# Unit matrix loaded first, and the turned tiles of the causal attention copied by ScalarE

## What was changed

The load of the unit matrix moves from the end of ScalarE's setup loads to their front, and TensorE waits for it at its first turn and no longer at its first instruction. In the core stage the copies of the "z" and "ln" turns go from VectorE to ScalarE. ScalarE makes them after the exponential of an even group n, for the turns that TensorE issues while it attends to groups n - 5 and n - 4; the last ones follow the last exponential. VectorE, which no longer sees those turns, waits for TensorE's turn of a z tile before it writes that tile again.

```diff
 def pe_program(t, k):
-    t.wait_ge(k.d_ident, 16)
     for b in range(NB):
...
             for j in [tt - 2] if 2 <= tt < NT - 1 else [NT - 3, NT - 2, NT - 1] if tt == NT - 1 else []:
+                if j == 0:
+                    t.wait_ge(k.d_ident, 16)
...
 def act_setup(s, k):
     w, cst = k.wts, k.cst
+    s.dma_start(out=k.ident, in_=cst["ident"][:, :]).then_inc(k.d_ident, 16)
     for dst, src in [
...
         s.dma_start(out=dst, in_=src).then_inc(k.d_setup, 16)
-    s.dma_start(out=k.ident, in_=k.cst["ident"][:, :]).then_inc(k.d_ident, 16)
...
+def act_place_turned(s, k, c, b, kind, n):
+    if kind == "ln":
+        act_place_normed(s, k, c, 3 * b + 2, n, core_turned(k, kind, n))
+    else:
+        s.copy(k.z_turned[n % 2], core_turned(k, kind, n))._wait_ge(k.cz, 16 * b + n + 1).then_inc(*c.on(k.cz_ev))
+
+def turns_in(n):
+    return [turn_before(i) for m in (n - 1, n) for i in tiles_from(m) if turn_before(i)]
...
 def act_attn_core(s, k, c, b):
...
         s.activation(out=k.p_core[n % 6], in_=core_buffer(k, "scores", n), func=AF.Exp, scale=0.125)._wait_ge(
             k.cs, CORE_GROUPS * b + n + 1).then_inc(*c.on(k.ce))
+        if n >= 4 and n % 2 == 0:
+            for turn in turns_in(n - 4):
+                act_place_turned(s, k, c, b, *turn)
...
+    for n in range(CORE_GROUPS - 4, CORE_GROUPS + 1, 2):
+        for turn in turns_in(n):
+            act_place_turned(s, k, c, b, *turn)
     rstd(NH - 1, 1)
+    act_place_turned(s, k, c, b, "z", 15)
...
 def dve_attn_core(v, k, c, b):
...
-        if turn_before(i):
-            place_turned(*turn_before(i))
+        if p == 0 and d >= 2:
+            v.wait_ge(k.cz, 16 * b + 2 * (d - 2) + side + 1)
         fixup(i)
...
-    place_turned("z", 15)
     norm_stats(14)
```

More of the change, by code:

```diff
@@ L1541, in norm @@
         dve_ln_apply(v, k, c, L, o)
[L1543 to L1549, removed]
     def between(d, p):
```

## The computation

```python
x = x + 0.5 * ffn(layernorm(x))     # top-4-of-16 router, then full softmax attention of 4 heads of 64
x = x + attn(layernorm(x))          # the causal attention, below
x = x + 0.5 * ffn(layernorm(x))     # the same ffn with the same weights

def attn(x):                        # T = 2048, H = 8, hd = 64
    q = rotary(rmsnorm((x @ Wq.T).reshape(B, T, 2 * H, hd)))
    k = rotary(rmsnorm((x @ Wk.T).reshape(B, T, 2 * H, hd)))
    v = (x @ Wv.T).reshape(B, T, H, 2 * hd)
    a = softmax(causal(q @ k / 8)).reshape(B, H, 2, T, T)
    out = (a[:, :, 0] - lam * a[:, :, 1]) @ v
    return (layernorm(out) * (1 - LAMBDA_INIT)).reshape(B, T, C) @ Wproj.T
```

## The kernel as it stood

| | |
|---|---|
| time, median of 3 runs | 1874.51 us (1871.64 to 1909.32) |
| profiled execution | 1868.16 us; span of its slowest core 1866.6 us, of all cores 1856.1 to 1866.6 us |
| TensorE busy | 1654.4 us, 89% |
| ScalarE busy | 1320.3 us, 71% |
| VectorE busy | 1221.4 us, 65% |
| GpSimd busy | 470.4 us, 25% |
| mean granted TensorE clock | 0.975 to 0.979 on the eight cores |

### Its profile

The page is one execution under the profiler, slowest core; times in us unless marked ns, Lnnn a source line. Parts: engine busy times, 40 slices in busy tenths (PEclk is TensorE's granted clock), DMA queues, the critical chain, the costliest instruction groups (busy, mean ns, idle before and its releaser), DMA issues.

```text
span 1866.6 us, 55506 instructions; the slowest of 8 cores (1856.1 to 1866.6 us)
## 1 busy us (share of the span) xinstructions
PE 1654.4 (89%) x22680; PEld 1142.4 (61%) x22788; DVE 1221.4 (65%) x2733; ACT 1320.3 (71%) x1628; POOL 470.4 (25%) x619
## 2 busy tenths in 40 slices
PE   4898899998899999898869788999989999989886
PEld 1365655446778888466645665445567788865664
DVE  5576677775577777556776366777746777775333
ACT  2349956668888887239941997666798888831897
POOL 2123100002336667301101110000132566651000
PEclk9999999999999999999989999999999999999999
DMA  8213303215100000212324211011340000002022
GB/s 204 34 68 61 50 17 137 93 58 167 30 25 14 14 14 3 47 47 104 137 80 91 64 48 30 35 46 57 120 100 14 14 16 23 2 13 35 25 81 81
DMA packets 45097, 107.24 MB, mean 57 GB/s; under 512 B 9444, under 2 KB 10484, under 8 KB 44856
## 3 DMA queue, kind: packets, MB, share of 16 engines
q0 software_dynamic: 29680, 77.93, 15.4%
q1 hardware_dynamic: 13926, 25.45, 3.8%
q10 hardware_dynamic: 1250, 0.31, 0.1%
HBM read 80.80 MB, written 39.91 MB: 65 GB/s over the span
## 4 chain that ended last, share of the span: by engine, by line
PE 60%; ACT 27%; DVE 6%; issue 3%; DMA 2%; ACTq 0%; POOL 0%; DVEq 0%; POOLq 0%
PE ps L792 18%; PE ps L922 11%; ACT reg_a L1078 9%; ACT scr L1078 7%; PE ps L895 6%; PE ps L875 5%; ACT scr L1161 4%; PE ps L528 4%; ACT pt L1078 3%; PE ps L665 3%; PE ps L649 3%; PE ps L652 3%; ACT qk_strm L1161 2%; PE ps L559 2%; PE ps L710 1%
## 5 line engine op out<-in xcount | busy, mean ns | idle before, releaser
L1161 ACT ACTIVATE scr<-ps 128x1024 bf16<-128x1024 f32 x364 | 356.7, 1042 | 60.2 <-PE ps L895 58.4
L710 PE MATMUL ps<-qk_strm 64*128 64x128 bf16 x4096 | 195.6, 220 | 73.3 <-ACT reg_a L1078 34.5
L1078 ACT ACTIVATE reg_a<-ps 128x1024 bf16<-128x1024 f32 x256 | 237.6, 1110 | 5.1 <-PE ps L710 4.7
L922 PE MATMUL ps<-big_b,scr 128*128 128x129 bf16 x2912 | 227.9, 222 | 10.2 <-DVE zstrip L1499 5.8
L792 PE MATMUL ps<-big_b,reg_a 128*128 128x512 bf16 x994 | 222.1, 381 | 1.8 <-issue 0.2
L710 PEld LDWEIGHTS ps<-qk_strm 64*128 64x128 bf16 x4096 | 124.0, 95 | 138.5 <-issue 125.2
L1161 ACT ACTIVATE qk_strm<-ps 128x1024 bf16<-128x1024 f32 x180 | 181.9, 1046 | 26.9 <-PE ps L895 25.9
L922 PEld LDWEIGHTS ps<-big_b,scr 128*128 128x128 bf16 x2912 | 177.2, 98 | 31.7 <-issue 13.3
L1078 ACT ACTIVATE scr<-ps 128x1024 bf16<-128x1024 f32 x172 | 167.6, 1071 | 4.0 <-PE ps L710 2.3
L792 PEld LDWEIGHTS ps<-big_b,reg_a 128*128 128x128 bf16 x1024 | 99.2, 98 | 115.4 <-issue 2.5
L1780 POOL TENSOR_TENSOR scr<-scr,tri_bf 128x256 bf16<-128x256 bf16 x172 | 116.2, 680 | 197.1 <-ACT scr L1161 197.1
(11 more groups left out here) (198 smaller groups left out, 3125.9 us busy)
## 6 DMA issues: line engine op xcount, KB each, us to landing
x_res<-x POOLq DMA_DIRECT2D x32, 512.0 KB, 10.5
y<-x_res POOLq DMA_DIRECT2D x32, 512.0 KB, 3.4
vhat_d<-vprod SPq DMA_DIRECT2D x32, 258.0 KB, 2.5
qhat_d<-zstrip SPq DMA_DIRECT2D x32, 256.0 KB, 2.3
qk_strm<-qhat_d SPq DMA_DIRECT2D x28, 256.0 KB, 2.9
big_b<-vhat_d POOLq DMA_DIRECT2D x4, 1032.0 KB, 7.4
big_b<-attn_wvT POOLq DMA_DIRECT2D x8, 512.0 KB, 4.2
wselg<-attn_wpT POOLq DMA_DIRECT2D x2, 2048.0 KB, 19.2
```

Of the source, the lines that this page charges most:

```text
L710: i = t.matmul(pw[:, hi * 512 + j * 128:hi * 512 + (j + 1) * 128], k.ksel[hi * 64:(hi + 1) * 64, hp * S + kt * 128:hp * S + (kt + 1) * 128 ...
L922: i = t.matmul(k.pb[m % 2][:, hi * 129:(hi + 1) * 129], k.p_core[n % 6][:, c0:c0 + 128], k.values(kt)[:, p * 129:(p + 1) * 129], start=(kt ...
L1078: s.activation(out=k.p_ffn[ci][n % 6], in_=ffn_buffer(k, "scores", n), func=AF.Exp, scale=0.125)._wait_ge(k.fs, FFN_GROUPS * f + n + 1).th ...
L1161: s.activation(out=k.p_core[n % 6], in_=core_buffer(k, "scores", n), func=AF.Exp, scale=0.125)._wait_ge(k.cs, CORE_GROUPS * b + n + 1).the ...
```

## Expected

TensorE was taken to bound the start (once the unit matrix arrives) and the core stage, VectorE the stage's end. 1874.5 - 11 (start) - 4 (both sequences, 2 x (4 - 2 - 4)) gave about 1859 us, range 1847 to 1869 us.

## Measured

New time over old: 0.9962, so close to no change.

| | before | after |
|---|---|---|
| time, median of 20 runs each | 1871.9 us (1869.02 to 1955.18) | 1867.47 us (1863.44 to 2035.81) |
| ratio, 95% interval | | 0.9962 (0.9952 to 0.9973) |
| spans of the eight cores, profiled execution | 1856.1 to 1866.6 us | 1849.7 to 1862.3 us |

The kernel became faster, by 0.4%. The long times in the brackets belong to executions in which one die had a lower granted clock; the ratio leaves them out, and of the last two experiments, on a chip where most executions were of that kind, only the profiled ones are used.

What follows compares the result with a forecast made beforehand.

Steps and rivals of the forecast that it cites:

- The start: Kernel start: TensorE begins near 12.4 us instead of 26.74 us; stage ends 13 us earlier, 11 us taken as gain.
- The middle: Core stage: about 24 copies on ScalarE delay 0.1 to 0.2 us each, some 4 us lost a sequence.
- VectorE's earlier fix-ups: Core stage: VectorE, relieved of copies, does its fix-ups earlier and gives back 2 us a sequence.
- The middle's mechanism: Core stage: copies of 1.01 us fill ScalarE's 40 us idle time, mostly while it waits for scores issued behind the turn.
- The end: Core stage's end: TensorE's 2.6 us wait for VectorE's copy goes and VectorE's chain shortens, about 4 us gained a sequence.
- The rival: Core stage's middle: ScalarE releases buffers late, 48 copies cost 1.01 us each, about 1917 us; slower by over 2%: 0.03.

Runs made afterwards that it cites:

- the last two experiments: Kernel before with unit matrix first, plus a second VectorE operation after middle turns' copies: releasing the buffer (profiled 1873.20 us), or behind the copy's release (profiled 1861.60 us).

## Looking back

### Why the prediction was right in its time and half wrong in its reasons

Measured: 1867.5 us as against 1871.9 us before, ratio 0.9962. Forecast: 1859 us, within 1847 to 1869 us, counted from 1874.5 us, the median of three earlier runs. The direction held, and the range by 1.5 us at its upper end; the gain was forecast at about 15 us and is 7.1 us by the ratio, 4.4 us between the medians.

**The main cause.** Two effects of opposite sign. Loading the unit matrix first makes the kernel 10.6 us faster: with that alone it took 1860.3 us beside 1870.8 us. Moving the copies of the turned tiles to ScalarE makes it slower: with that alone it took 1876.4 us. The loss is in the middle of the causal attention, 4.2 us in each of the two sequences (231.0 to 235.2 us from the 35th to the 239th of its 272 exponentials, by 3.7 to 4.9 us on every core). The strongest reason for it that the runs show is that a turn's PSUM buffer comes free later, 1.66 us after TensorE's turn instead of 1.12 us: ScalarE's copy takes 1.02 us instead of 0.68 us, and it stands behind an exponential. The next user of that buffer, in the ring of three that scores, quarters of the output projection and turns share, waits for it; TensorE's waits for these copies grew from 0.2 to 3.0 us on one core. With the matrix first and the copies left on VectorE the middle took 231.0 us; with extra VectorE work that held the buffer for 0.56 us more it took 238.2 us, and 233.0 us with the same work behind the release.

**The start: right.** The prediction said that the wait for the unit matrix, and nothing behind it, holds TensorE until 26.74 us, and that 11 us of the 13 us would reach the end. The first router's row numbers came 12.0 us earlier, and the kernel with this alone gained 10.6 us.

**The middle: the size of one term was off, and another term was not there.** The prediction put 24 copies of 1.01 us into 40 us of ScalarE's idle time, priced each at 0.1 to 0.2 us of delay, about 4 us a sequence, and took 2 us off for VectorE's earlier fix-ups. The net loss was near the delay without the credit (4.2 us over 22 copies, 0.19 us each). The 2 us did not show: TensorE's wait for the fix-ups is 3.3 us before and after. The step that failed is this credit; with it the middle's net cost was put at 2 us and measured 4.2 us, 4.4 us too small over both sequences.

**The middle's mechanism: only half seen.** The prediction spoke of ScalarE's time. A ScalarE copy of the same size that releases nothing made the middle 2.0 us longer, so it is not the whole, and a release as late as the change's costs 5.2 us with ScalarE untouched. The parts do not simply add up: together they are more than 4.2 us. With the change VectorE has 0.68 us less to do for each copy, and 0.5 us of added VectorE work for each cost 2.0 us a middle, so relief there may give some back after all, hidden in the sum. That was not run by itself, and the shares stay open.

**The end: right in kind, half in size.** The prediction took 4 us a sequence for a wait of 2.6 us for VectorE's copy that goes, and for a shorter chain through VectorE. The wait did go. The end, from the last exponential to the next router's row numbers, became 2.3 us shorter (29.7 to 27.4 us), with 0.3 us lost just ahead of it: a term put at twice its size, 4 us over both sequences. About half of the 2.3 us is TensorE's clock, for which the prediction had no term (below). TensorE's wait moved in part to VectorE's additions (1.1 us), since the last fix-ups and additions still run on VectorE. With the unit matrix first and only the last pair's copies on ScalarE the kernel took 1856.7 us, the shortest time of all: most of the end's gain without the middle's loss.

**The rival** in which each of 48 copies costs its whole 1.01 us was far off: the middle lost 0.19 us a copy, and ScalarE's idle time in it fell from 33.6 to 19.1 us, so most of the copies' time did go where ScalarE had waited.

### What to carry to other kernels

When a copy moves to an idle engine, price two things and not one: the engine's time, and the moment at which the copy gives its buffer back. On a ring of three buffers in strict order, half a microsecond later per turn cost about 0.2 us each, although the new engine had had 34 us of idle time in the stretch for 22 us of copies. A move that helps where the old engine sets the pace (here the last pair of tiles) can harm where it does not; moving only that part took 1856.7 us as against 1860.3 us for moving nothing, both with the matrix first (their intervals overlap; the traces show 2.1 us less at the end and 0.8 us more ahead of it in each sequence).

### What the runs showed of the hardware that was not expected

- A small load can wait long behind others. The 32 KB unit matrix landed 17.8 us after its issue at 8.68 us, amid the large loads of x on another queue, and 1.9 us after its issue at 1.06 us, ahead of them; on the eight cores it took 12.1 to 18.1 us before and 1.7 to 1.9 us after. Whether x's loads or the eleven ahead of it on its own queue held it is not shown. The Trainium skill, page "DMA: Bandwidth & Descriptors", section "Queues, rings and completion order", says that each DMA engine takes turns between the queues that have work for it; the trace agrees in so far as the load finished, at 26.5 us, while x was still arriving until 37.2 us.
- The end of the core stage was lengthened by TensorE's clock as well. On 13 of 16 occasions before the change the granted clock fell to half, 1.2 GHz of 2.4, for 3.4 or 6.8 us, in or just after TensorE's wait for VectorE's copy; the end then took 29.4 to 31.0 us, and 28.5 or 28.6 us without such a fall. After the change it did not fall until the last 1.5 us of the end, and the end took 27.3 to 27.6 us on every core. So about half of the 2.3 us gained there is clock: the ends without a fall before were only 1.1 us longer than those after. Stretches of core 4 before the change, from the last exponential on, the fall and the whole end, and then the end after the change (the third number from the right is the granted clock):

```profile
739.70:745.20 5.50, 3.65 (x56) 3.06 (x54) 5.43 (x15) 0.98 (x1) 5.25 (x7) 1.00 0.00 1
745.20:752.00 6.80, 5.47 (x26) 3.81 (x27) 5.06 (x16) 1.00 (x4) 4.75 (x6) 0.50 0.09 12
739.70:770.40 30.70, 24.77 (x170) 14.35 (x168) 22.66 (x68) 5.58 (x15) 10.00 (x12) 0.87 0.12 20
```

```profile
734.80:762.10 27.30, 21.68 (x163) 12.30 (x160) 19.73 (x61) 8.32 (x18) 10.80 (x12) 1.00 0.14 23
```

- VectorE is not free although it is busy for only 73% of the middle (167.72 of 230.80 us): 0.5 us of work put behind each of the 22 copies cost 2.0 us a middle.
